# Soft-MoE logits in one orientation, with the combine maximum subtracted by a small matmul

## What was changed

The logits are made in one orientation only, with slots on the partitions. Each of the four tiles of a batch gives the dispatch exponentials as before; its maximum is now taken by a tensor_scalar that also writes the negated tile to SBUF, and a tree of three minimum operations combines the four negated tiles. TensorE turns the result, VectorE reduces it to a negated maximum for each token, splits it into a high and a low part, TensorE turns these, and VectorE spreads them with a mask over eight rows. A matmul of ones with these rows adds the negated maximum into the four logit banks, and a second exponential reads them and writes the combine weights straight to SBUF in the orientation that the combine matmul wants. The combine's sums come from a column of ones beside the processed slots. Batch 1's logits use the same four banks.

```diff
--- before.py
+++ after.py
...
+        rneg = sb("rneg", [P, TB])
+        rsplit = sb("rsplit", [P, 2 * TB])
+        rhigh = sb("rhigh", [P, TB], fp32r)
+        shift_of = x_sb[0:2 * TB, 0:TB, :]
+        shift = diag[0:2 * TB, 0:TB, :]
+        proc = rows[:, 0:B * JS * (D + 2)].rearrange("p (b j d) -> p b j d", b=B, j=JS)
+        lmax = xk[:, :]
+        lneg = hr2
+        rden = sb("rden", [P, T])
-        combP = wval[:, :, :, :].rearrange("p e c d -> p (e c d)").rearrange("p (b j n) -> p b j n", b=B, j=JS)
+        combE = wval[:, :, :, :].rearrange("p e c d -> p (e c d)").rearrange("p (b j n) -> p b j n", b=B, j=JS)
-        proc = slotrow[:, :].rearrange("p (b j d) -> p b j d", b=B, j=JS)
...
                     pool.wait_ge(disp_added, j + 1)
                 pool.tensor_scalar(permT[:, j, :], slotrow[:, :], slot_id[:, j:j + 1], None, ALU.is_equal)\
                     .then_inc(permT_ready, 1)
+            pool.wait_ge(xn_ready, T)
+            pool.memset(shift_of[:, :, :], 0.0).then_inc(shift_mask_ready, 1)
+            for half in range(2):
+                pool.wait_ge(shift_mask_ready, half + 1)
+                pool.affine_select(out=shift_of[:, :, :], in_=shift_of[:, :, :], compare_op=ALU.not_equal, fill=1.0,
+                                   base=-TB * half, pattern=[[-1, TB], [0, P]], channel_multiplier=1)\
+                    .then_inc(shift_mask_ready, 1)
+            pool.wait_ge(permT_ready, J)
+            pool.memset(proc[:, :, :, D:D + 2], 1.0).then_inc(proc_ones_ready, 1)
             for b in range(B):
...
@@ -672,33 +686,45 @@
             z_squares(1)
 
             def exponent(u):
+
                 act.wait_ge(max_ready, u + 1)
                 if u >= PR:
                     act.wait_ge(probT_ready, u - PR + 1)
-                act.activation(prob[:, u % PR, :], bank(u % 4), ACT.Exp, bias=rowsum[:, 0, u:u + 1],
+                act.activation(prob[:, u % PR, :], bank(u % JS), ACT.Exp, bias=rowsum[:, 0, u:u + 1],
                                accum_out=rowsum[:, 1, u:u + 1]).then_inc(exp_ready, 1)
 
             def take_dispP(u):
-                b, j = u // (JS + TB), u % (JS + TB)
+                b, j = u // JS, u % JS
                 act.wait_ge(probT_ready, u + 1)
                 act.activation(dispP[:, b, :, P * j:P * j + P], bank(4 + u % 2).rearrange("p (i n) -> p i n", i=TB),
                                ACT.Copy).then_inc(dispP_ready, 1)
 
-            def take_combP(u):
-                b, i = u // (JS + TB), u % (JS + TB) - JS
-                act.wait_ge(probT_ready, u + 1)
-                act.activation(combP[:, b, :, P * i:P * i + P], bank(5).rearrange("p (j n) -> p j n", j=JS),
-                               ACT.Copy).then_inc(combP_ready[1], 1)
-
-            for u in range(NL + LAG):
-                if u == 5:
-                    take_zn_hi(1)
-                if u >= LAG and is_dispatch(u - LAG):
-                    take_dispP(u - LAG)
-                elif u >= LAG and (u - LAG) % 2:
-                    take_combP(u - LAG)
-                if u < NL:
-                    exponent(u)
+            def combine_exponent(u):
+
+                act.wait_ge(shifted, u + 1)
+                act.activation(combE[:, u // JS, u % JS, :], bank(u % JS), ACT.Exp).then_inc(combE_ready, 1)
+
+            exponent(0)
+            exponent(1)
+            take_zn_hi(1)
+            exponent(2)
+            take_dispP(0)
+            exponent(3)
+            take_dispP(1)
+            take_dispP(2)
+            take_dispP(3)
+            for u in range(JS):
+                combine_exponent(u)
+            exponent(4)
+            exponent(5)
+            take_dispP(4)
+            exponent(6)
+            take_dispP(5)
+            exponent(7)
+            take_dispP(6)
+            take_dispP(7)
+            for u in range(JS, NL):
+                combine_exponent(u)
             for b in range(B):
                 for k in range(KF):
                     n = KF * b + k
@@ -706,7 +732,7 @@
                     act.activation(hT[:, b, k, :], bank(n % 4), ACT.Gelu).then_inc(hT_ready, 1)
             for b in range(B):
                 act.wait_ge(down_ready, b + 1)
-                act.activation(proc[:, b, :, :], bank((6, 0)[b]).rearrange("p (j d) -> p j d", j=JS), ACT.Copy)\
+                act.activation(proc[:, b, :, 0:D], bank((6, 0)[b]).rearrange("p (j d) -> p j d", j=JS), ACT.Copy)\
                     .then_inc(proc_ready, 1)
 
...
-                    clip_norm(1)
-                if u == 4:
-                    normalise(1)
-                if u == 7:
-                    take_zn_lo(1)
-                if 2 <= u < NL + 2:
-                    v = u - 2
-                    dve.wait_ge(exp_ready, v + 1)
-                    dve.reciprocal(rowsum[:, 2, v:v + 1], rowsum[:, 1, v:v + 1]).then_inc(den_ready, 1)
-                    if is_dispatch(v):
-                        dve.wait_ge(den_ready, v + 1)
-                        dve.tensor_scalar(prob[:, v % PR, :], prob[:, v % PR, :], rowsum[:, 2, v:v + 1], None,
-                                          ALU.mult).then_inc(prob_ready, 1)
-                if u < NL:
-                    dve.wait_ge(logit_ready, u + 1)
-                    dve.tensor_reduce(rowsum[:, 0, u:u + 1], bank(u % 4), X, ALU.max, negate=True)\
-                        .then_inc(max_ready, 1)
-                v = u - LAG
-                if v >= 0 and not is_dispatch(v) and v % 2 == 0:
-                    b, i = v // (JS + TB), v % (JS + TB) - JS
-                    dve.wait_ge(probT_ready, v + 1)
-                    dve.tensor_copy(combP[:, b, :, P * i:P * i + P],
-                                    bank(4).rearrange("p (j n) -> p j n", j=JS)).then_inc(combP_ready[0], 1)
-                if u == 15:
-                    take_slots(0)
+            def column_max(u):
+
+                dve.wait_ge(logit_ready, u + 1)
+                if u % JS == 0 and u:
+                    dve.wait_ge(lmaxT_ready, u // JS)
+                if u % JS >= 2:
+                    dve.wait_ge(tree_ready, (JS - 1) * (u // JS) + u % JS - 1)
+                out = lmax if u % JS == 0 else lneg[:, u % 2, :]
+                dve.tensor_scalar(out, bank(u % JS), -1.0, None, ALU.mult, ALU.min,
+                                  accum_out=rowsum[:, 0, u:u + 1]).then_inc(max_ready, 1)
+
+            def tree(b, j):
+
+                dve.wait_ge(max_ready, JS * b + j + 1)
+                if j > 1:
+                    dve.wait_ge(tree_ready, (JS - 1) * b + j - 1)
+                dve.tensor_tensor(lmax, lmax, lneg[:, j % 2, :], ALU.min).then_inc(tree_ready, 1)
+
+            def row_max(b):
+
+                dve.wait_ge(lmaxT_ready, b + 1)
+                dve.tensor_reduce(rneg[:, :], bank(7).rearrange("p (i n) -> p i n", i=TB), X, ALU.min)\
+                    .then_inc(rneg_ops, 1)
+                if b:
+                    dve.wait_ge(rsplitT_ready, b)
+                dve.wait_ge(rneg_ops, 2 * b + 1)
+                dve.tensor_copy(rhigh[:, :], rneg[:, :]).then_inc(rneg_ops, 1)
+                dve.wait_ge(rneg_ops, 2 * b + 2)
+                dve.tensor_copy(rsplit[:, 0:TB], rhigh[:, :]).then_inc(rsplit_ready, 1)
+                dve.tensor_tensor(rsplit[:, TB:2 * TB], rneg[:, :], rhigh[:, :], ALU.subtract).then_inc(rsplit_ready, 1)
+
+            def spread_shift(b):
+
+                dve.wait_ge(rsplitT_ready, b + 1)
+                dve.wait_ge(shift_mask_ready, 3)
+                if b:
+                    dve.wait_ge(shifted, JS * b)
+                dve.tensor_tensor(shift[:, :, :], bank(7)[0:2 * TB, 0:P].unsqueeze(1).to_broadcast([2 * TB, TB, P]),
+                                  shift_of[:, :, :], ALU.mult).then_inc(shift_ready, 1)
+
+            def normalise_dispatch(u):
+                dve.wait_ge(exp_ready, u + 1)
+                dve.reciprocal(rowsum[:, 2, u:u + 1], rowsum[:, 1, u:u + 1]).then_inc(den_ready, 1)
+                dve.wait_ge(den_ready, u + 1)
+                dve.tensor_scalar(prob[:, u % PR, :], prob[:, u % PR, :], rowsum[:, 2, u:u + 1], None,
+                                  ALU.mult).then_inc(prob_ready, 1)
+
+            column_max(0)
+            column_max(1)
+            clip_norm(1)
+            tree(0, 1)
+            normalise(1)
+            normalise_dispatch(0)
+            column_max(2)
+            tree(0, 2)
+            take_zn_lo(1)
+            normalise_dispatch(1)
+            column_max(3)
+            tree(0, 3)
+            normalise_dispatch(2)
+            row_max(0)
+            normalise_dispatch(3)
+            spread_shift(0)
+            column_max(4)
+            column_max(5)
+            tree(1, 1)
+            take_slots(0)
+            normalise_dispatch(4)
+            column_max(6)
+            tree(1, 2)
+            normalise_dispatch(5)
+            column_max(7)
+            tree(1, 3)
+            normalise_dispatch(6)
+            row_max(1)
+            normalise_dispatch(7)
```

(177 more changed lines are left out.)

## What the kernel has to compute

```python
# x: (2, 512, 128); slot_embeds: (8, 64, 128), that is 512 slots; w1: (128, 512); w2: (512, 128)
xn = rms_norm(x, gamma_x)
se = rms_norm(slot_embeds, gamma_slot)
logits = einsum('bsd,etd->bset', xn, se)
dispatch = softmax(logits, axis=1)                       # over the 512 tokens, for each slot
slots = einsum('bsd,bset->betd', xn, dispatch)
h = gelu(slots @ w1)
processed = h @ w2
combine = softmax(logits.reshape(b, s, e * t), axis=-1)  # over the 512 slots, for each token
out = einsum('bnd,bsn->bsd', processed.reshape(b, e * t, d), combine)
```

## The kernel as it stood

| | |
|---|---|
| median of 3 executions | 134.38 us (133.86 to 135.61) |
| profiled execution: span | 131.8 us |
| busy: TensorE, weight loads | 109.5 us (83%), 88.8 us (67%) |
| busy: VectorE | 88.5 us (67%) |
| busy: ScalarE | 69.1 us (52%) |
| busy: GpSimd | 55.3 us (42%) |

### Its profile

How to read it: one execution, slowest core, us unless ns; L and a number is a source line. 1 busy time by engine, 2 the same in 40 slices (tenths; PEclk the granted TensorE clock), 3 DMA queues, 4 the chain that set the end, 5 groups by cost and what they waited for, 6 DMA issues and landing times.

```text
span 131.8 us, 2026 instructions
## 1 busy us (share of the span) xinstructions
PE 109.5 (83%) x704; PEld 88.8 (67%) x704; DVE 88.5 (67%) x227; ACT 69.1 (52%) x131; POOL 55.3 (42%) x40
## 2 busy tenths in 40 slices
PE   0893752499554989999997999999999999999991
PEld 0792531277333768779986876878766767899991
DVE  2388999998999978759964225999975764000331
ACT  3334463899875775243296011679956839801100
POOL 7020099999999999899910012040000000000000
PEclk9999777556999999999999999999999999999999
DMA  3939999400000000000000000000000000000022
GB/s 102 270 90 351 345 289 296 135 0 0 0 5 0 2 0 0 0 5 0 0 5 0 0 0 0 2 0 0 5 0 0 0 0 0 5 0 0 5 79 80
DMA packets 7981, 6.82 MB, mean 52 GB/s; under 512 B 786, under 2 KB 6692, under 8 KB 7972
## 3 DMA queue, kind: packets, MB, share of 16 engines
q1 hardware_dynamic: 7808, 6.63, 17.0%
q10 hardware_dynamic: 164, 0.07, 0.2%
HBM read 6.18 MB, written 0.52 MB: 51 GB/s over the span
## 4 chain that ended last, share of the span: by engine, by line
PE 60%; DVE 25%; ACT 8%; issue 3%; DMA 2%; ACTq 0%; DVEq 0%
PE ps L1368 5%; PE ps L1410 5%; PE ps L1397 5%; PE ps L1377 5%; PE ps L1219 3%; PE ps L1327 3%; PE ps L1349 3%; PE ps L1222 3%; PE ps L1328 3%; DVE xqf L787 2%; DVE stat L883 2%; DMA x_sb<-in_x_dram 2%; DVE xql L972 2%; PE ps L1082 2%; PE ps L1353 2%
## 5 line engine op out<-in xcount | busy, mean ns | idle before, releaser
L497 POOL TENSOR_SCALAR permT<-slotrow,slot_id 128x1024 fp32r<-128x1024 f32 x8 | 23.2, 2921 | 0.6 <-PE ps L1222 0.6
L1068 DVE SCALAR_TENSOR_TENSOR dispT<-ps,rowsum,xn 128x128 f32<-128x128 f32 x8 | 2.8, 351 | 15.8 <-PE ps L1410 15.8
L1051 DVE TENSOR_REDUCE rowsum<-ps 128x1 f32<-128x512 f32 x16 | 11.0, 688 | 3.2 <-PE ps L1356 2.2
L678 ACT ACTIVATE hsq<-ps,rowsum 128x512 f32<-128x512 f32 x16 | 11.1, 695 | 1.6 <-DVE rowsum L1051 1.4
L487 POOL TENSOR_SCALAR perm<-iota_s,route 128x1024 fp32r<-128x1024 f32 x4 | 11.6, 2907 | 0.0
L487 POOL TENSOR_SCALAR permT<-iota_s,route 128x1024 fp32r<-128x1024 f32 x4 | 11.3, 2834 | 0.0
L1368 PEld LDWEIGHTS ps<-ident,hsq 128*128 128x128 f32 x64 | 7.9, 141 | 3.8 <-issue 1.9
L503 POOL TENSOR_TENSOR stat<-stat,neghalf 128x2 f32<-128x2 f32 x4 | 2.8, 704 | 18.0 <-DVE stat L1006 18.0
L1183 PE MATMUL ps<-ident,hr 128*128 128x128 f32 x32 | 5.1, 283 | 5.6 <-ACT hr L584 5.5
L1368 PE MATMUL ps<-ident,hsq 128*128 128x128 f32 x64 | 9.6, 272 | 0.2 <-issue 0.2
L1183 PEld LDWEIGHTS ps<-ident,hr 128*128 128x128 f32 x32 | 3.4, 140 | 7.4 <-ACT hr L584 7.2
(11 more groups left out here) (214 smaller groups left out, 292.7 us busy)
## 6 DMA issues: line engine op xcount, KB each, us to landing
wkey<-in_L_cond_w_key_dram SPq DMA_DIRECT2D x1, 2048.0 KB, 8.7
x_sb<-in_x_dram SPq DMA_DIRECT2D x2, 256.0 KB, 3.3
w_sb<-in_L_ffn_w_dram SPq DMA_DIRECT2D x2, 256.0 KB, 4.0
v<-in_L_ffn_w_dram SPq DMA_DIRECT2D x2, 256.0 KB, 9.7
out_dram<-dispT SPq DMA_DIRECT2D x4, 128.0 KB, 2.2
se<-n_L_ffn_slot_embeds_dram SPq DMA_DIRECT2D x1, 256.0 KB, 2.9
w<-in_L_cond_weight_dram ACTq DMA_DIRECT2D x1, 64.0 KB, 2.7
wr<-in_L_cond_w_recept_dram SPq DMA_DIRECT2D x1, 64.0 KB, 2.6
```

What stands on the lines that cost most here:

```text
L497: pool.tensor_scalar(permT[:, j, :], slotrow[:, :], slot_id[:, j:j + 1], None, ALU.is_equal)\
L678: act.activation(prob[:, u % PR, :], bank(u % 4), ACT.Exp, bias=rowsum[:, 0, u:u + 1], accum_out=rowsum[:, 1, u:u + 1]).then_inc(exp_ready, 1)
L1051: dve.tensor_reduce(rowsum[:, 0, u:u + 1], bank(u % 4), X, ALU.max, negate=True)\
```

## On the chip

The edit cost 12.4% of the run time.

The changed kernel takes 151.74 us (median of four executions, 149.67 to 152.64) against 134.19 us. Executions of one kernel lie up to 3 us apart, so the ratio is taken over the faster ones of each alone: 1.124 times the time of before, 95% interval 1.114 to 1.134. The profiled execution has a span of 149.9 us where the kernel before had 131.8.

What follows compares the result with a forecast made beforehand. The prediction took TensorE's own list of work to bound the Soft-MoE stage before the change. 134.4 us plus 9.5 for the serial order plus 3 for the fallen clock gave 147 us, range 141 to 152.

Steps and rivals of the forecast that it cites:

- The bound before: In the Soft-MoE stage of the kernel before, TensorE's own list of work is the bound, busy 27.32 of 27.50 us.
- The removed matmuls: In the Soft-MoE stage, TensorE loses some 9 us of work and gains some 3; by this alone about 6 us less.
- the way to the other side: The batches' wait chains overlap with slots and logits, TensorE stays the bound, 6 us come through: 128 us; chance faster 0.04.
- The serial order: Batch 1's logits wait for batch 0's maximum chain and exponentials; up projection starts about 119 instead of 109.35 us: +9.5 us.
- The clock: TensorE, idle two thirds of two VectorE stretches, may lose clock; slots and subtractions at half speed cost 3 us.

## Looking back

### Why the time came out where it was forecast, and which term was too small

**Main cause.** The change turned a stage that TensorE filled into a serial one. The combine maximum of a batch passes through VectorE, TensorE, VectorE, TensorE, VectorE, TensorE and ScalarE before its banks are free; batch 1 stands behind it. The stage went from 27.09 to 42.86 us with VectorE no busier (22.41 and 21.86 us). Three parts, 6.5, 4.2 and 4.8 us, make up 15.5 of these 15.8 us; the first two save 0.3 us more together than one by one:

| part | how it was isolated | stage, us | worth |
|---|---|---|---|
| half clock of TensorE on the chain | idle gaps filled with useless matmuls | 36.39 | 6.5 |
| batch 1 behind batch 0's subtractions, exponentials and slot matmuls | batch 0's subtractions, exponentials and slot matmuls moved behind batch 1's logits | 38.68 | 4.2 |
| both | both edits | 31.92 | 10.9 |
| the maximum chain within the batches | what then stays over before (27.09) | | 4.8 |

With the maximum chain left out and the gaps filled, the stage took 27.31 us, 4.6 less than with both edits, so nearly all of the 4.8 us is the chain itself and not the maxima that write a tile or the second exponentials, which that kernel still has. The 4.2 us are not divided further: the run that gave them took away the wait for the banks and moved batch 0's four slot matmuls, which stood in front of batch 1's logits for 5.16 us of the chain.

**The bound before: right.** The forecast took TensorE's list of work for what bounds the stage; TensorE was busy 26.91 of its 27.09 us.

**The removed matmuls, 6 us that stay unseen: right, and stronger than argued.** The shorter list of TensorE was counted as 6 us less work that the serial order hides. The forecast gave the way to the other side, that the shorter list of TensorE comes through, a chance of 4 in 100. Even with the whole maximum chain left out the kernel took 137.8 us. In its trace TensorE waits for the norms of batch 1 and for ScalarE, and is at half clock again. By that trace the logits of the second orientation had also been the work that it did in that time.

**The serial order, 9.5 us: right.** The forecast put the stage's end 9.5 us later because batch 1 must wait for batch 0's maximum and exponentials. With the clock held at 1.00 by filling the gaps, the same order costs 36.39 less 27.09, or 9.3 us. The steps fit too, and not only the sum: in that run batch 0's spread row was ready 14.9 us after the stage's first matmul, batch 1's first maximum began at 20.6 and its spread row was ready at 32.1, where the forecast had 15.2, 20.2 and 32.2. The forecast came to it by walking through the list of one engine after the other with the durations of the kernel before; the new operations cost what their neighbours did (0.69 us for a maximum with its tile, and 0.08 for reading the accumulator; 0.69 for a tree step).

**The clock, 3 us: too small by half.** The forecast charged 3 us for slot matmuls and subtractions at a fallen clock. With the idle gaps filled by useless matmuls the stage was 6.5 us shorter and the time 6.05 us (151.74 to 145.69). It took the fall from an earlier stretch of the kernel before. But slot matmuls and subtractions cost 4.5 of the 6.5 us, and the turns on the chain, 2.0 us, were left out. Behind both stretches in which VectorE is busy nearly throughout (90 to 94 and 110 to 114 us), the granted clock was 0.50, the lower of the two levels (1.2 GHz): a turn of four blocks took 1.13 instead of 0.67 us, the first two slot matmuls of batch 0 took 3.25 instead of 1.98, and all four of batch 1 took 6.02 instead of 3.63, at a clock that rose only within the last of them. The Trainium skill, "TensorE: Matmul & The Clock Gate", section "HAM oscillation — how this bites in real kernels", tells of matmuls that start cold after every wait because the idle time throttled the clock. The traces agree: 0.50 behind both stretches with the gaps empty, 1.00 in every stretch of the stage with them filled, and VectorE's work the same (21.86 us). The waits here are many and short: the longest idle time of TensorE in the stage was 2.2 us.

**The rest.** With 9.5 and 3 us the forecast was 147 us, and 151.74 was measured, just inside the upper end of its range, 152. Besides the 3.5 us of clock, the stage began 2.2 us later in the profiled execution (83.88 against 81.69 us). Together that is more than the 4.7 us that were missed, since the profiled executions lie 18.1 us apart and the medians 17.55. The instructions ahead of the stage do not explain that: with the same ones, kernels of these experiments began it at 81.47 and at 84.02 us. The delay is there long before: one small copy on VectorE (of xT) began at 29.35 us in the changed kernel, and at 27.13 in the run that had the stage at 81.47. What causes it, and whether the change has a share in it, stays open.

### What to carry to other kernels

Work taken from the busiest engine is worth its time only if that engine then has something else to do: walk the new order engine by engine, and look for a value that must return through three engines before the next tile may start. Where a change opens idle stretches on TensorE, read the granted clock of stretches like them in the trace at hand and charge everything that stands behind the gap at that clock, the turns as well as the long matmuls. A batch that shares its banks with the one before it stands behind all that this one has in front of the release; here 4.2 us of the stage went with that wait and with slot matmuls that stood in front of batch 1's logits. Other banks were not tried, but the place of the release, and of work that can wait, is part of such a change.

### What the hardware showed that was not expected

Useless work made the kernel faster: 41 matmuls into unused banks took 6.05 us off the time (6.47 off the stage), although each stands in TensorE's list ahead of work that the chain wants. They raised TensorE's busy time in the stage only from 31.92 to 33.47 us, since the work behind them ran at twice the clock.
